# B on token partitions from the rows of the C product, turned once for both ways

## What was changed

For blocks of tokens 2 and up of all eight (block = `segment(s)[2]`), the product of the C rows now also makes the B rows of both ways: 64 output rows instead of 32. The copy to `cst` has 64 rows. For a forward segment, four transposes (`turn_b`) put B of both ways into PSUM, and ScalarE saves it (`save_b`) to `bts`; the first diagonal stands behind step 13 instead of 11 (12 while segment 0 runs). For the way back over the same tokens ScalarE copies B of that way from `bts` to PSUM (`bring_b`), with no work of TensorE. The first two blocks (both ways) keep `b_t`. The core of the diff:

```diff
+        xcb = sb("xcb", [DI, 2 * K * N])
+        cst = sb("cst", [2 * K * N, HC])
+        bts = sb("bts", [128, CQ, TB, K, N])
+        def by_rows(s):
+            return segment(s)[2] > 1
+        def brought(s):
+            return by_rows(s) and segment(s)[1] == 1
+            def save_b(s):
+                act.wait_ge(bt_ready, by_pe(s))
+                act.activation(bts[:, segment(s)[2] % CQ].rearrange("p i k n -> p (i k n)"),
+                               ps[:, SB_, 0:TB * K * N], ACT.Copy).then_inc(bt_saved, 1)
+            def bring_b(s):
+                q = segment(s)[2]
+                act.wait_ge(bt_saved, q - 1)
+                act.wait_ge(x_delta, s + 1)
+                act.activation(ps[:, SB_, 0:TB * N].rearrange("p (i n) -> p i n", n=N), bts[:, q % CQ, :, 1, :], ACT.Copy
+                               ).then_inc(bt_brought, 1)
+                    if n == 9 and s + 2 < NSEG and brought(s + 2):
+                        bring_b(s + 2)
+                    if n == 12 and s + 2 < NSEG and by_rows(s + 2) and not brought(s + 2):
+                        save_b(s + 2)
-                dve.wait_ge(bt_ready, s + 1)
+                if brought(s):
+                    dve.wait_ge(bt_brought, by_act(s))
+                elif by_rows(s):
+                    dve.wait_ge(bt_saved, segment(s)[2] - 1)
+                else:
+                    dve.wait_ge(bt_ready, by_pe(s))
-                    if n == (12 if s == 0 else 11) and s + 2 < NSEG:
+                    if s + 2 < NSEG and n == (13 if by_rows(s + 2) and not brought(s + 2) else 12 if s == 0 else 11):
                         diagonal(s + 2, 0)
-                pe.matmul(ps[0:K * N, c_bank[s], :], xc[:], u[:, tokens(s)], start=True, stop=True
+                pe.matmul(ps[0:2 * K * N, c_bank[s], :], xcb[:], u[:, tokens(s)], start=True, stop=True
                           ).then_inc(c_ready, 1)
+            def turn_b(s):
+                pe.wait_ge(c_copied, rows_copied(s))
+                rows = slice(K * N, 2 * K * N)
+                for i in range(TB):
+                    m = pe.transpose(ps[:, SB_, i * K * N:(i + 1) * K * N], cst[rows, i * 128:(i + 1) * 128],
+                                     con("ident")[rows, rows])
+                m.then_inc(bt_ready, 1)
-                    if n == 10 and s + 2 < NSEG:
+                    if n == 10 and s + 2 < NSEG and not by_rows(s + 2):
                         b_t(s + 2)
+                    if n == 11 and s + 2 < NSEG and by_rows(s + 2) and not brought(s + 2):
+                        turn_b(s + 2)
```

More of the change, by code:

```diff
@@ L127, in bass_lm_tower @@
         cvt = sb("cvt", [DI, DI])
-        xb = sb("xb", [DI, K, N])
-        xc = sb("xc", [DI, K * N])
+        xcb = sb("xcb", [DI, 2 * K * N])
+        xc = xcb[:, 0:K * N]
+        xb = xcb[:, K * N:2 * K * N].rearrange("p (k n) -> p k n", k=K)
         wdt = sb("wdt", [DI, K, DI])
@@ L173, in bass_lm_tower @@
         xe = sb("xe", [DI, HC])
-        cst = sb("cst", [K * N, HC])
+        cst = sb("cst", [2 * K * N, HC])
+        bts = sb("bts", [128, CQ, TB, K, N])
         carry = sb("carry", [DI, N])
@@ L272, in bass_lm_tower @@
             "du_t", "du_t_copied", "b_t", "b_diag"))
+        bt_saved, bt_brought = sem("b_t_saved"), sem("b_t_brought")
         c_ready, c_copied, carried = sem("c_rows"), sem("c_rows_copied"), sem("carried")
@@ L321, in rows_copied, with by_pe, by_act, b_cols @@
             return segment(s)[2] + 1
+        def by_rows(s):
+            return segment(s)[2] > 1
+        def brought(s):
+            return by_rows(s) and segment(s)[1] == 1
+        def by_pe(s):
+            return sum(not brought(r) for r in range(s + 1))
+        def by_act(s):
+            return sum(brought(r) for r in range(s + 1))
+        def b_cols(s, i):
+            w = K * N if by_rows(s) and segment(s)[1] == 0 else N
+            return ps[:, SB_, i * w:i * w + N]
         def copied(t, i, g):
@@ L426, in _ @@
                     sp.wait_ge(c_copied, rows_copied(s))
-                    sp.dma_start(crow[q], cst[:]).then_inc(c_stored[q], 16)
+                    sp.dma_start(crow[q], cst[0:K * N]).then_inc(c_stored[q], 16)
                     sp.wait_ge(c_stored[q], 16)
@@ L540, in _ @@
             act.wait_ge(c_ready, 1)
-            act.activation(cst[:], ps[0:K * N, c_bank[0], :], ACT.Copy).then_inc(c_copied, 1)
+            act.activation(cst[:], ps[0:2 * K * N, c_bank[0], :], ACT.Copy).then_inc(c_copied, 1)
             act.preload_act_table_set("natural_log_exp_and_others")
@@ L556, in copy_c @@
                 opt_ge(act, c_stored[q - 1], 16, q > 0)
-                act.activation(cst[:], ps[0:K * N, c_bank[s], :], ACT.Copy).then_inc(c_copied, 1)
+                act.activation(cst[:], ps[0:2 * K * N, c_bank[s], :], ACT.Copy).then_inc(c_copied, 1)
+            def save_b(s):
[8 more added lines that the diff above has]
+                               ).then_inc(bt_brought, 1)
             def copy_dut(s):
@@ L921, in diagonal @@
             def diagonal(s, i):
-                dve.wait_ge(bt_ready, s + 1)
+                if brought(s):
[4 more added lines that the diff above has]
+                    dve.wait_ge(bt_ready, by_pe(s))
                 opt_ge(dve, b_ready, 4 * (4 * (s - 1) + 3 + i // 2), s > 0)
-                dve.tensor_tensor(bd[:, i], ps[:, SB_, i * N:(i + 1) * N].unsqueeze(2).to_broadcast([128, N, PG]),
+                dve.tensor_tensor(bd[:, i], b_cols(s, i).unsqueeze(2).to_broadcast([128, N, PG]),
                                   con("id32").unsqueeze(1).to_broadcast([128, N, PG]), ALU.mult).then_inc(d_built, 1)
```

## The computation

```python
x_dbl = jnp.einsum('bkdl,kcd->bkcl', xs, x_proj_w)
dts, Bs, Cs = jnp.split(x_dbl, [R_, R_ + N_], axis=2)
delta = jax.nn.softplus(dts + dt_b[None, :, :, None])
def step(h, inp):
    dt, ut, bt, ct = inp
    h = jnp.exp(dt[..., None] * A) * h + (dt * ut)[..., None] * bt[:, :, None, :]
    y = jnp.einsum('bkdn,bkn->bkd', h, ct)
    return (h, y)
```

## The kernel as it stood

| what | value |
|---|---|
| time, median of 3 | 509.4 us (509.35 to 509.8) |
| profiled execution, time / span | 507.93 us / 506.2 us |
| busy share PE, DVE, ACT, POOL | 91%, 88%, 76%, 69% |
| chain that ended last, by engine | PE 55%, DVE 17%, ACT 10%, POOL 10% |
| L949 scans: count, busy | 192 + 64, 237.2 + 75.6 us |
| L925 diagonals: count, busy, mean | 64, 42.6 us, 669 ns |
| L1228 B product: count, busy | 128, 17.0 us |
| c_rows to c_rows in the chain, segments 6 to 9 | 24.2 us (241.57, 265.60, 289.83) |
| idle of PE before the sum at 317.71 us (a way back is being prepared) | 0.23 us, released by POOL |
| idle of ACT before the decay at 316.56 us (same stretch) | 0.50 us, released by DVE |

### One profiled run, no edit

The page is one execution under the profiler, slowest core; times in us unless marked ns, Lnnn a source line. Parts: engine busy times, 40 slices in busy tenths (PEclk is TensorE's granted clock), DMA queues, the critical chain, the costliest instruction groups (busy, mean ns, idle before and its releaser), DMA issues.

```text
span 506.2 us, 7099 instructions
## 1 busy us (share of the span) xinstructions
PE 459.0 (91%) x2372; PEld 231.9 (46%) x2372; DVE 445.4 (88%) x517; ACT 386.1 (76%) x698; POOL 348.2 (69%) x183
## 2 busy tenths in 40 slices
PE   3693689999999899999999999999899898999996
PEld 3552344344544444444444344544445343366655
DVE  6997687999999999999999999999999999837555
ACT  3374587888898889889898888898889887854530
POOL 0343266797888888887879797888888887744200
PEclk9997779999999999999999999999999999999999
DMA  8505624444436353444555545646344555354201
GB/s 265 165 1 176 254 89 166 172 166 174 176 157 234 138 209 166 175 199 174 207 201 201 194 186 193 206 169 243 148 190 167 186 229 207 116 169 135 74 10 43
DMA packets 24147, 85.17 MB, mean 168 GB/s; under 512 B 3629, under 2 KB 13998, under 8 KB 15662
## 3 DMA queue, kind: packets, MB, share of 16 engines
q1 hardware_dynamic: 22082, 81.31, 43.9%
q0 software_dynamic: 1152, 3.15, 2.1%
q10 hardware_dynamic: 876, 0.26, 0.3%
HBM read 80.90 MB, written 3.80 MB: 167 GB/s over the span
## 4 chain that ended last, share of the span: by engine, by line
PE 55%; DVE 17%; ACT 10%; POOL 10%; issue 6%; DMA 1%; SPq 0%; POOLq 0%; DVEq 0%; ACTq 0%
PE ps L1269 28%; PE ps L1248 9%; POOL big L475 8%; DVE big L949 6%; PE ps L1346 5%; ACT big L573 4%; ACT ps L589 4%; POOL du L465 2%; DVE xe L876 2%; DVE big L765 2%; PE ps L1175 2%; PE ps L1214 1%; PE ps L1228 1%; DMA big<-tokrow 1%; PE ps L1355 1%
## 5 line engine op out<-in xcount | busy, mean ns | idle before, releaser
L475 POOL TENSOR_TENSOR big<-big 128x1024 f32<-128x1024 f32 x128 | 301.1, 2364 | 56.7 <-DVE big L949 54.6
L949 DVE TENSOR_TENSOR_SCAN big<-ps,carry,big 128x512 f32<-128x512 f32 x192 | 237.2, 1270 | 9.9 <-ACT ps L589 8.1
L1269 PE MATMUL ps<-big,cf 128*128 128x512 f32 x512 | 240.3, 603 | 5.0 <-POOL big L475 5.0
L589 ACT ACTIVATE ps<-dl,na 128x512 f32<-128x512 f32 x256 | 176.1, 698 | 22.6 <-DVE big L949 21.5
L573 ACT ACTIVATE big<-ps 128x512 f32<-128x512 f32 x252 | 135.8, 595 | 28.7 <-PE ps L1248 28.7
L1269 PEld LDWEIGHTS ps<-big,cf 128*128 128x128 f32 x512 | 92.0, 190 | 116.0 <-issue 95.2
L1248 PE MATMUL ps<-bd,dut 32*128 32x256 f32 x1024 | 76.1, 412 | 7.6 <-ACT big L573 3.4
L949 DVE TENSOR_TENSOR_SCAN big<-ps,big 128x512 f32<-128x512 f32 x64 | 75.6, 1211 | 6.7 <-ACT ps L589 6.3
L1248 PEld LDWEIGHTS ps<-bd,dut 32*128 32x128 f32 x1024 | 48.1, 190 | 56.6 <-issue 30.2
L925 DVE TENSOR_TENSOR bd<-ps,cf 128x512 f32<-128x512 f32 x64 | 42.6, 669 | 3.1 <-PE ps L1248 1.7
L465 POOL TENSOR_TENSOR du<-dl,u 128x512 f32<-128x512 f32 x15 | 19.1, 1271 | 25.4 <-DVE dl L917 25.4
(11 more groups left out here) (182 smaller groups left out, 353.1 us busy)
## 6 DMA issues: line engine op xcount, KB each, us to landing
big<-crow SPq DMA_DIRECT2D x64, 1024.0 KB, 4.7
big<-wsum SPq DMA_DIRECT2D x24, 128.0 KB, 2.1
big<-wsum POOLq DMA_DIRECT2D x24, 128.0 KB, 2.3
big<-tokrow SPq DMA_DIRECT2D x2, 1024.0 KB, 7.3
big<-wr SPq DMA_DIRECT2D x1, 2048.0 KB, 12.0
wsum<-big SPq DMA_DIRECT2D x1, 2048.0 KB, 7.6
wes<-wsum SPq DMA_DIRECT2D x16, 128.0 KB, 3.9
h_t<-z SPq DMA_DIRECT2D x8, 128.0 KB, 2.2
```

The lines of the kernel that those rows point to most:

```text
L475: pool.tensor_tensor(pv[:, at % NPV], hb[:, s % 2, 2 * j:2 * j + 2, :], cr[:, blk % NCR, n:n + 2, :], ALU.mult).then_inc(p_done, 1)
L589: act.activation(ps[:, AB + st % NA, :], dl[:, s % 3, :], ACT.Exp, scale=na[:, k * N + n:k * N + n + 1]).then_inc(a_ready, 1)
L949: dve.tensor_tensor_scan(h, way(ps[:, AB + st % NA, :]), h, initial, ALU.mult, ALU.add).then_inc(scan_done, 1)
L1269: pe.matmul(ps[:, YB, :], con("cen128"), pv[:, at % NPV, w, :], start=False, stop=stop).then_inc(sum_done, 1)
```

## Expected

The prediction took TensorE to carry the chain of waits in forward stretches, with VectorE nearly as full. It summed 0.3 us over four stretches to +1.2 us, 0 for the way back, giving 510.5 us, range 508.3 to 511.7.

## On the chip

The kernel needs nearly the same time, 0.29% more.

| | before | after |
|---|---|---|
| time, median of 22 executions each | 508.59 us (506.61 to 510.83) | 509.87 us (507.62 to 511.4) |
| ratio after / before | | 1.0029, 95% interval 1.0018 to 1.0041 |
| span of the profiled execution | 506.2 us | 508.2 us |

The account below looks back on a forecast made before the run.

Parts of the forecast that it names:

- The moved diagonal sets the time: Forward stretches, VectorE: the first diagonal leaves its hole for a dense piece, so the later scan comes at most 0.38 us later.
- Its size: Forward stretches: 0.59 us less 0.21 us of waiting, nearer 0.3 us, over four stretches +1.2 us; first segments lose little.
- The way back: Six stretches preparing a way back: removing the B product buys nothing, the new ScalarE copy fits an idle 0.50 us: 0.
- TensorE frees 0.55 us in a forward stretch: Forward stretches, TensorE: eight B matmuls of 0.99 us give way to four transposes of about 0.44 us.
- that the copies and decays behind come that much earlier: Forward stretches: copies and decays behind TensorE's next bursts can come about 0.55 us earlier.
- Saving B falls into idle time of ScalarE: ScalarE: the copy that saves B for later falls into idle time.
- The way to the other side: TensorE's chain sets the period, VectorE's gaps absorb the diagonal; six stretches gain 0.55 us less losses, 506.5 us; faster: chance 0.18.

## Looking back

### Why the prediction was right

The prediction forecast 510.5 us against 509.4, a loss of 1.1 us; measured were 1.5 us by the ratio (0.9 to 2.1) and 1.28 us between the medians. A stretch here runs from one segment's delta instruction on VectorE to the next segment's. The five forward stretches begin in segments 1 and 6 to 9, where B of a forward segment is now made from rows. Point by point:

- **The moved diagonal sets the time: right, and the main cause.** VectorE's first diagonal had run inside a hole in which VectorE waited for a decay anyway. Moved behind a later scan, it left the hole empty (an idle 1.04 us) and made a gapless piece of VectorE's work longer: 9.47 us instead of 9.16 us between the same two scans. With the diagonal moved alone, in a kernel otherwise as before, the five forward stretches were 24.52, 24.51, 24.15, 24.30 and 24.51 us, within 0.03 us of the changed kernel's; together +1.05 us of its +1.18 us.
- **Its size: right in the sum, partly by luck.** The prediction priced a moved diagonal at 0.59 us less a slack of 0.21 us, nearer 0.3 us after small gaps, counted four full stretches and took the two in a sequence's first segment as nearly free. Three stretches lost 0.30 to 0.32 us, as priced. One that was counted in full, from segment 7 into the first segment of the second sequence, lost only 0.14 us; one that was counted as free lost 0.10 us; and 0.13 us of the 1.18 us came with the rest of the change, not with the diagonal. These errors cancel to within 0.02 us of the forecast 1.2 us.
- **The way back: right.** The B product removed there stood ahead of a wait for GpSimd, which grew from 0.23 to 1.38 us. ScalarE's new 0.20 us copy fell into an idle stretch. Those stretches stayed at 23.23 and 23.03 us.
- **TensorE frees 0.55 us in a forward stretch: right (0.56 us from start to next start); that the copies and decays behind come that much earlier: wrong in size.** The burst behind started only 0.13 us earlier after the delta (9.58 against 9.71 us). The sums ahead of it still started 0.36 us earlier; 0.23 us of that was lost because the burst also waits for ScalarE's copy of the transposed du.
- **Saving B falls into idle time of ScalarE: wrong.** The saving copy stood ahead of that du copy and took 0.16 us from its start to the next instruction's. While VectorE set the stretch this cost little: everything but the diagonal together adds at most 0.03 us to a stretch, so the sum was hardly touched. With the diagonal back in its hole the stretches gained only 0.13 us each against before; with the saving copy put behind the du copy too, 0.27 to 0.31 us.
- **The way to the other side (TensorE sets the period, six stretches gain 0.55 us less some losses, 506.5 us): not what the change did, but not out of reach as a time.** With the diagonal back in its hole and the saving copy behind the du copy the kernel took 505.37 us against 509.08 us, about 2.5 us less at equal clock. Its mechanism was half right: the five forward stretches gave 0.27 to 0.31 us each and not 0.55 us, 1.45 us in all, because VectorE's own 8.86 us between those two scans then set the pace; about 0.5 us more came in segment 0, and the last half microsecond has no known cause.

Not settled is the exact size of the loss. Behind the set-up the profiled executions show +1.18 us in five forward stretches and 0.22 us less in the sixth (segment 0, counted from TensorE's first sum there). The clock ahead of them differs between executions, and for the 22 executions of the kernel before it is not on record. Against executions of the kernel before in two other batches the changed kernel is slower at both levels of the mean clock, but unevenly: 509.93 us (16 executions) against 509.70 and 509.24 us up to 0.973, and 509.28 us (6) against 507.37 and 507.69 us from 0.976. So that it lost is clear, and whether 1.0 or 1.5 us is not.

### What to carry to other kernels

An instruction that sits in its own engine's waiting time is free, and moving it is not: before a step is placed later for a new producer's sake, read whether the rows at its new place have any idle time left. Here a diagonal that cost nothing in its hole cost 0.30 to 0.32 us a stretch behind a later scan. Work taken from the engine that fills the chain is worth only what the next-latest release allows; here 0.13 us of 0.56 us arrived at the next burst, in part because a new copy had been put ahead of the one that the burst waited for. Where differences of 0.2% drown in the spread of the executions, the spacing of one instruction per period shows them: stretches that the change did not touch agreed within 0.02 us.

### What the runs showed of the hardware

Executions of one and the same kernel differed by up to 4.2 us (506.61 to 510.83 us over 22 of the kernel before), and their times went with TensorE's mean granted clock: over 23 executions in another batch the median was 509.70 us up to 0.973 and 507.37 us from 0.976. In the profiled executions the clock differed only early on, while the first segments are set up: 0.68 before and 0.52 after from 40 to 72 us, and 1.00 in both from 0 to 40 and from 72 to 505 us. Views of stretches of the profiled executions, before and then after (stretch; busy us and instructions of PE, PEld, DVE, ACT, POOL; granted clock; share and rate of DMA):

```profile
50.00:55.00 5.00, 3.62 (x33) 2.01 (x27) 1.29 (x2) 2.24 (x4) 0.00 (x0) 0.50 0.44 132
55.00:60.00 5.00, 4.32 (x33) 2.21 (x30) 3.15 (x5) 2.52 (x5) 1.27 (x1) 0.81 1.00 418
```

```profile
50.00:55.00 5.00, 3.62 (x25) 1.56 (x22) 1.99 (x4) 2.41 (x5) 0.00 (x0) 0.50 0.56 190
55.00:60.00 5.00, 4.32 (x22) 2.99 (x24) 2.38 (x3) 1.51 (x3) 1.27 (x1) 0.50 1.00 418
```

After the same 3.62 us of work in 5 us at the lower level (0.50, which is 1.2 GHz), the clock rose to 2.4 GHz for part of the next stretch in one execution (0.81) and not in the other. Both levels of the mean clock came with the kernel before and with the changed one (0.976 or more in 10 of 23 executions of before in one batch and 2 of 11 in another, in 6 of 22 of the changed kernel), so the runs don't show that the change has a part in it.
